# Retention's query blocks set by transfers, context's high parts moved between engines, and a layer norm read from PSUM, in a two-layer decoder kernel

**Profile.** One profiled execution on the slowest core, in us unless ns is written; L12 is line 12 of the kernel. 1 busy time (PEld: TensorE's weight loads), 2 busy tenths in 40 slices (PEclk: granted clock), 3 DMA queues, 4 the chain that ended last, 5 costly groups with the idle time before them and its releaser, 6 DMA issues.

```text
span 2371.5 us, 36464 instructions
## 1 busy us (share of the span) xinstructions
PE 2140.3 (90%) x12528; PEld 1972.1 (83%) x12528; DVE 1048.1 (44%) x1707; ACT 960.9 (41%) x1667; POOL 803.0 (34%) x665
## 2 busy tenths in 40 slices
PE   5799999999878797789999999979999999999997
PEld 4788878888767676778788888869999999999987
DVE  7455656556555486346555556646500003000032
ACT  3355545455552354255554555532222223111141
POOL 0334333234445433343323333222222222222234
PEclk9899999999779787999999999979999999999999
DMA  4455445445311100464544554311111111111123
GB/s 162 126 151 143 129 130 152 116 131 141 116 57 32 47 0 18 138 174 123 152 132 116 143 150 122 106 47 60 62 63 59 56 61 62 62 61 54 62 73 98
DMA packets 131162, 230.57 MB, mean 97 GB/s; under 512 B 40024, under 2 KB 84312, under 8 KB 130968
## 3 DMA queue, kind: packets, MB, share of 16 engines
q1 hardware_dynamic: 131096, 229.71, 33.4%
HBM read 174.12 MB, written 55.53 MB: 97 GB/s over the span
## 4 chain that ended last, share of the span: by engine, by line
PE 55%; DVE 4%; POOL 3%; ACT 3%; issue 2%; DMA 1%; SPq 0%; POOLq 0%; DVEq 0%; ACTq 0%
PE psS L319 11%; PE psS L321 11%; PE psS L320 11%; PE psO L1736 3%; PE psJ L319 2%; PE psJ L320 2%; PE psJ L321 2%; PE psT L319 2%; PE psT L320 2%; PE psT L321 2%; PE psS L1695 1%; PE psT L1722 1%; POOL cT_lo L544 1%; PE psO L319 1%; PE psS L1722 1%
## 5 line engine op out<-in xcount | busy, mean ns | idle before, releaser
L741 POOL TENSOR_TENSOR fw_lo<-raw,fw_hi 128x1024 fp32r<-128x1024 f32 x96 | 236.5, 2464 | 550.3 <-ACT fw_hi L1019 550.3
L319 PE MATMUL psS<-hid_hi,fw_hi 128*128 128x400 f32 x1152 | 397.8, 345 | 3.5 <-DVE hid_lo L1622 3.0
L321 PE MATMUL psS<-hid_hi,fw_lo 128*128 128x400 f32 x1152 | 398.9, 346 | 0.0
L320 PE MATMUL psS<-hid_lo,fw_hi 128*128 128x400 f32 x1152 | 398.5, 346 | 0.0
L556 POOL TENSOR_TENSOR pT<-p,pT 128x600 fp32r<-128x600 f32 x128 | 188.7, 1474 | 608.5 <-ACT pT L837 607.2
L1213 DVE TENSOR_REDUCE psS<-psS 100x1 f32<-100x722 f32 x256 | 234.7, 917 | 228.3 <-PE psS L1695 227.9
L319 PE MATMUL psJ<-cT_hi,wk_hi 128*128 128x362 f32 (+1 forms) x512 | 191.5, 374 | 92.3 <-POOL cT_lo L544 53.5
L1622 DVE TENSOR_TENSOR hid_lo<-h_act,hid_hi 128x800 fp32r<-128x800 f32 x32 | 38.9, 1281 | 530.1 <-ACT hid_hi L1108 530.1
L319 PEld LDWEIGHTS psS<-hid_hi,fw_hi 128*128 128x128 f32 x1152 | 217.1, 188 | 7.1 <-DVE hid_lo L1622 4.7
L321 PEld LDWEIGHTS psS<-hid_hi,fw_lo 128*128 128x128 f32 x1152 | 218.4, 190 | 0.0
L320 PEld LDWEIGHTS psS<-hid_lo,fw_hi 128*128 128x128 f32 x1152 | 217.0, 188 | 0.0
(11 more groups left out here) (306 smaller groups left out, 4530.5 us busy)
## 6 DMA issues: line engine op xcount, KB each, us to landing
kS<-k_parts SPq DMA_DIRECT2D x384, 180.5 KB
raw<-ffn_dram SPq DMA_DIRECT2D x96, 512.0 KB, 3.4
k_parts<-kst SPq DMA_DIRECT2D x64, 362.0 KB, 3.3
k_parts<-kst SPq DMA_DIRECT2D x64, 360.0 KB, 2.9
ctx_raw<-ctxT_dram SPq DMA_DIRECT2D x32, 361.0 KB, 3.8
qS<-q_parts SPq DMA_DIRECT2D x192, 50.0 KB, 2.5
q_parts<-qst SPq DMA_DIRECT2D x16, 400.0 KB, 2.7
ctx_late<-ctxT_dram SPq DMA_DIRECT2D x14, 362.0 KB, 4.4
```

The costliest lines, as they stand in the source:

```text
L319: nc.tensor.matmul(out, st[0], mv_[0], start=first, stop=False)
L320: nc.tensor.matmul(out, st[0], mv_[1], start=False, stop=False)
L321: return nc.tensor.matmul(out, st[1], mv_[0], start=False, stop=last)
L741: nc.gpsimd.tensor_tensor(fw.lo[:, e, :], raw[:, e, :], fw.hi[:, e, :], ALU.subtract)\
```

**Timings so far.**

| what | value |
|---|---|
| median of three runs | 2371.09 us |
| profiled execution, its time and its span | 2373.31 us, 2371.5 us |
| TensorE matmuls busy | 2140.3 us (90%) |
| VectorE, ScalarE, GpSimd busy | 1048.1 (44%), 960.9 (41%), 803.0 us (34%) |
| mean granted TensorE clock | 0.937 |
| TensorE's share of the chain that ended last | 55% |
| a low part of half a context chunk on GpSimd | 0.95 us |
| load of chunks 2 and 3, issue to landing | 4.4 us |
| 240 to 600 us, attention 0: TensorE busy, granted clock | 331.29 of 360 us, 0.96 |
| 860 to 920 us, retention: TensorE busy, granted clock | 58.19 of 60 us, 0.84 |

**Task.**

```python
x = _layernorm(x + _L0_attn_ref(x, lmlg, theta, last_conv_init))        # long convolution
x = _layernorm(x + _L0_xattn_ref(x, ctx_1024, Wq, bq, Wk, bk, Wv, bv, Wo, bo))  # 16 heads, 722 keys
x = _layernorm(x + _L0_ffn_ref(x, U1, V1, b1, U2, V2, b2))              # low rank, gelu
x = _layernorm(x + _L1_attn_ref(x, Wq, Wk, Wv, Wo, gn_weight, gn_bias)) # retention
x = _layernorm(x + _L1_xattn_ref(x, ctx_1024, mask, Wq, Wkv, Wproj, bproj))
x = _layernorm(x + _L1_ffn_ref(x, w1_w, ..., w3_s))                     # 512-2048-2048-2048-512

def _L1_attn_ref(x, Wq, Wk, Wv, Wo, gn_weight, gn_bias):
    q, k, v = (proj(Wq), proj(Wk), proj(Wv))        # 16 heads of 32
    q, k = _apply_rope(q, cos, sin), _apply_rope(k, cos, sin)
    qk = jnp.einsum('bhtd,bhsd->bhts', q, k) * (1.0 / np.sqrt(DH)) * decay[None]
    out = jnp.einsum('bhts,bhsd->bhtd', qk, v)      # then a norm per head, and Wo
```

**Modification.**

1. Retention: ScalarE and VectorE split a batch's queries at full width (128 partitions) into a new tile `qs`, and eight transfers in SBUF set the parts into `qbd`. They are issued on the SyncE queue, ahead of the loads for the second cross attention.
2. Attention: all four high parts of the second context half are made on ScalarE, right after pair 4's even probabilities; GpSimd makes the four low parts before its job for pair 4's odd probabilities, not after it.
3. Convolution: no copy to SBUF; statistics and result are read from PSUM, in four banks; the transposes back, their splits and the first query products are interleaved with the norm. The query products use two banks instead of four. The norm's counter `ln_y` moves by one group of eight.

```diff
+        qs = pair("qs", [P, C, T])
...
+        conv_bank = [psO[:, :], psJ[:, :], psT[:, 0:KA], psT[:, KA:2 * KA]]
...
+        q_bank = [bank4[1], bank4[3]]
...
-            sp.wait_ge(R.rope, R_UNITS)
+            def query_blocks(b):
+                wait_apart(sp, R.q_low, b + 1)
+                wait_apart(sp, R.s_mm, C * b)
+                for dst, src in ((qbd.hi, qs.hi), (qbd.lo, qs.lo)):
+                    for j in range(G):
+                        r = slice(HD * j, HD * (j + 1))
+                        sp.dma_start(dst[r, :, j, :].bitcast(fp32), src[r, :, :].bitcast(fp32)).then_inc(R.q_ready, 16)
...
             context(1, 0)
...
                     for t in range(PAIRS):
                         if t == 4 and not last:
-                            half_own(b + (NB - 1) * L, 2)
-                            half_own(b + (NB - 1) * L, 3)
+                            for c in range(C):
+                                half_lo(b + (NB - 1) * L, c, 1)
                         odd_probs_lo(L, b, t)
...
-                        if t == 4 and not last:
-                            for c in range(C):
-                                half_lo(b + (NB - 1) * L, c, 1)
...
                         even_probs(b, t)
+                        if t == 4 and not last:
+                            for c in range(C):
+                                half_hi(L, b + 1, c, 1)
...
-                        if t in (2, 4) and not last:
-                            half_hi(L, b + 1, 0, t // 2 - 1)
-                            half_hi(L, b + 1, 1, t // 2 - 1)
+                        if t == 2 and not last:
+                            half_hi(L, b + 1, 0, 0)
+                            half_hi(L, b + 1, 1, 0)
...
+                wait_apart(act, R.q_ready, 32 * G * b)
+                nc.scalar.activation(qs.hi[:, :, :], qk[0][:, :, ts], ACT.Copy).then_inc(R.q_hi, 1)
                 wait_apart(act, R.s_mm, C * b)
-                for j in range(G):
-                    r = slice(HD * j, HD * (j + 1))
-                    last = nc.scalar.activation(qbd.hi[r, :, j, :], qk[0][r, :, ts], ACT.Copy)
-                last.then_inc(R.q_hi, 1)
...
-                for j in range(G):
-                    r = slice(HD * j, HD * (j + 1))
-                    last = nc.vector.tensor_tensor(qbd.lo[r, :, j, :], qk[0][r, :, ts], qbd.hi[r, :, j, :],
-                                                   ALU.subtract)
-                last.then_inc(R.q_ready, 1)
+                nc.vector.tensor_tensor(qs.lo[:, :, :], qk[0][:, :, ts], qs.hi[:, :, :], ALU.subtract).then_inc(R.q_low, 1)
...
-                dve.wait_ge(ln_y, LN_CONV + b + 1)
-                norm_stats(LN_CONV + b, b % 2, y[:, b % 2, :])
-                if b >= 1:
-                    norm_apply(LN_CONV + b - 1, (b - 1) % 2, y[:, (b - 1) % 2, :], b - 1)
...
+            def conv_norm(b):
+                dve.wait_ge(ln_in, LN_CONV + b + 1)
+                norm_stats(LN_CONV + b, b % 2, conv_bank[b % 4][0:T, :])
+
+            def conv_apply(b):
+                norm_apply(LN_CONV + b, b % 2, conv_bank[b % 4][0:T, :], b)
...
+                if b >= 3:
+                    transposed_lo(LN_CONV + b - 3, b - 3)
```

More of the change, by code:

```diff
@@ L210, in decoder_kernel @@
         rk, rv = pair("rk", [P, C, D]), pair("rv", [P, C, D])
+        cos_at = top[0]
         cosx, sinx = at("cosx", [P, 2, HALF], fp32), at("sinx", [P, 2, HALF], fp32)
+        top[0] = cos_at
+        qs = pair("qs", [P, C, T])
         top[0] = shared_end
@@ L233, in decoder_kernel @@
         bank4 = [t[:, i:i + KA] for i in (0, KA) for t in psS]
+        conv_bank = [psO[:, :], psJ[:, :], psT[:, 0:KA], psT[:, KA:2 * KA]]
         def tx_at(n):
-            return (bank4[2 + n % 2] if n // NB == LN_FFN0 // NB else bank4[n % 4])[:, 0:C * T]
+            if n // NB == LN_CONV // NB:
+                return bank4[n % 2 * 2][:, 0:C * T]
+            if n // NB == LN_FFN0 // NB:
+                return bank4[2 + n % 2][:, 0:C * T]
+            return bank4[n % 4][:, 0:C * T]
+        q_bank = [bank4[1], bank4[3]]
         nraw = psS[0][0:T, KEYS + 2 * T:KEYS + 2 * T + 2]
@@ L260, in sems @@
             return namedtuple("Sems", names)(*[sem(prefix + n) for n in names.split()])
-        A = sems("att_", "ctx_in0 ctx_in1 more_in late_a late_b ctx_hi ctx_even ctx_odd half_hi half_own half_lo k_mm k_hi k_lo kd_out0 kd_out1 ks_in0 ks_in1 ks_in2 ks_in3 v_mm v_hi v_lo "
+        A = sems("att_", "ctx_in0 ctx_in1 more_in late_a late_b ctx_hi ctx_even ctx_odd half_hi half_lo k_mm k_hi k_lo kd_out0 kd_out1 ks_in0 ks_in1 ks_in2 ks_in3 v_mm v_hi v_lo "
                          "q_mm q_hi q_lo q_out0 q_out1 qs_in0 qs_in1 qs_in2 qs_in3 s_mm maxed nm_hi nm t_mm rows_set st_mm exped pt_hi lo_even lo_odd pv_mm "
@@ L266, in decoder_kernel @@
         F = sems("ffn0_", "p_mm p_hi p_lo h_mm h_act h_hi h_lo acc_mm q_hi q_lo")
-        R = sems("ret_", "tables_in q_mm q_raw rot_mm cos sin rope zero kb_hi k_ready x_ready q_hi q_ready v_mm v_hi "
+        R = sems("ret_", "tables_in q_mm q_raw rot_mm cos sin rope zero kb_hi k_ready x_ready q_hi q_low q_ready v_mm v_hi "
                          "v_lo s_mm decayed p_hi p_lo pv_mm g_sum g_mean g_dev g_sq g_sum2 g_eps g_root g_norm to_mm "
@@ L492, in _ @@
             blocks("ro", 0, 2)
-            sp.wait_ge(R.rope, R_UNITS)
+            def query_blocks(b):
[5 more added lines that the diff above has]
+                        sp.dma_start(dst[r, :, j, :].bitcast(fp32), src[r, :, :].bitcast(fp32)).then_inc(R.q_ready, 16)
+            sp.wait_ge(R.zero, 2)
+            query_blocks(0)
+            with nc.sync.Fori(1, NB) as b:
+                query_blocks(b)
             context(1, 0)
@@ L537, in half_lo @@
             def half_lo(n, c, i):
[L539 to L542, removed]
+                wait_apart(pool, A.half_hi, 8 * n + 4 * i + c + 1)
                 src, hi, lo = half_part(c, i)
                 nc.gpsimd.tensor_tensor(lo, src, hi, ALU.subtract).then_inc(A.half_lo, 1)
[L546 to L550, removed]
             def odd_probs_lo(L, b, t):
@@ L590, in shift, with add_bias @@
                   .then_inc(A.shift, 1)
[L592 to L596, removed]
+            def add_bias(L, b, n, done):
+                if not (isinstance(n, int) and n == NB):
+                    wait_apart(pool, ln_y, n - NB)
+                nc.gpsimd.tensor_tensor(resid[:, 0, :], x_res[:, b, :], rows[:, :], ALU.add).then_inc(done, 1)
             def split_ffn0(n):
@@ L614, in batch @@
                                 half_lo(b + (NB - 1) * L, c, 0)
-                        if t == 4 and not last:
-                            for c in range(C):
-                                half_lo(b + (NB - 1) * L, c, 1)
                         if t == 6:
-                            add_bias(L, b, None, base + b, A.resid_done)
+                            add_bias(L, b, base + b, A.resid_done)
                         if L == 0 and last and t - 1 in FFN0_AT:
@@ L778, in half_hi @@
                 else:
-                    act.wait_ge(A.late_a, 16 * (n + 1))
+                    act.wait_ge((A.late_a, A.late_b)[i], 16 * (n + 1))
                 if c == 0:
@@ L783, in half_hi, with query_hi @@
                 nc.scalar.activation(hi, src, ACT.Copy).then_inc(A.half_hi, 1)
[L785 to L796, removed]
+            def query_hi(L, u):
+                n = 2 * C * L + u
+                act.wait_ge(A.q_mm, n + 1)
+                if u >= 2:
+                    act.wait_ge((A.q_out0, A.q_out1)[u % 2], 16 * (n // 2))
+                dst, src = qst[:, u % 2, 0, :], q_bank[u % 2][:, 0:HALF]
+                if L == 0:
+                    nc.scalar.activation(dst, src, ACT.Identity, bias=col("bq", u % C)).then_inc(A.q_hi, 1)
+                else:
+                    nc.scalar.activation(dst, src, ACT.Copy).then_inc(A.q_hi, 1)
             def keys_hi(L, b, g, i):
@@ L937, in _ @@
                 values_hi(0, 0, j)
[L938 to L944, removed]
+            values_hi(0, 0, 4)
+            transposed_hi(LN_CONV, 0)
+            transposed_hi(LN_CONV + 1, 1)
+            values_hi(0, 0, 5)
+            for b in range(2, 5):
                 transposed_hi(LN_CONV + b, b)
             act.wait_ge(A.mask_out, 16)
-            queries_hi(0)
+            for u in range(2 * C):
+                query_hi(0, u)
+                if u < 3:
+                    transposed_hi(LN_CONV + 5 + u, 5 + u)
             for i in range(2):
@@ L1047, in _ @@
             act.wait_ge(R.rope, R_UNITS)
-            act.wait_ge(R.zero, 2)
             operands_hi(0)
@@ L1076, in _ @@
                 values_hi(1, 0, j)
-            queries_hi(1)
+            for u in range(2 * C):
+                query_hi(1, u)
             for i in range(2):
@@ L1185, in keys_lo, with query_lo @@
                     nc.vector.tensor_tensor(lo, psJ[:, 0:kn], hi, ALU.subtract).then_inc(A.k_lo, 1)
[L1187 to L1195, removed]
```

(107 more changed lines are left out.)

**Forecast.** TensorE was taken to set the pace in attention, source of almost all the effect: 2371 - 52 (wait) - 14 (half clock) + 12 (new waits) - 7 (convolution) - 3 (retention) = 2307 us, between 2285 and 2342.

**Outcome.** Run time went down by 3.8%.

The kernel takes a median of 2284.16 us (2279.42 to 2287.41, four runs) against 2374.13 us for the kernel before (four runs on the same chip): a ratio of 0.962, 95% interval 0.9591 to 0.9648.

The account below looks back on a forecast made before the run.

Parts of the forecast that it names:

- The main cause: Attention: almost all of the effect, as TensorE waits once a batch for context's low parts, which GpSimd could begin earlier.
- The wait itself: Attention: TensorE's wait for the second half's low parts goes, about 3.7 us a batch, 52 us in 14 batches.
- The half clock behind the wait: Attention: part of some 3 us at half clock goes too, perhaps 1 us a batch, 14 us.
- The part given back: Attention: 10 to 15 us of the gain lost again to waits that come next; 12 us in the sum.
- Convolution: Convolution's norm: without the copy and with four banks, queries begin at half; 7 us saved.
- Retention: Retention: one subtraction instead of four quarter-width ones relieves VectorE; worth 3 us, with the eight transfers hidden.
- The way to slower: Attention: second half's transfer comes late, ScalarE stalls 1.8 us a batch for 14 batches; about 2396 us, slower 0.02.

**Why the forecast had the right cause and too small a gain.**

**The main cause.** The gain comes from the order of GpSimd's work in attention. Before, it first waited for pair 4's odd probabilities and then made the low parts of the context's second half, for which TensorE stood idle 3.6 to 3.7 us in each of 14 batches. With the low parts ahead of that wait, and the high parts they need made earlier, the attention part alone brought 2375.7 down to 2290.2 us, the order alone, with GpSimd's own two copies kept, to 2293.0 us; and the full change with the old order of GpSimd took 2371.7 us. TensorE's waits for these low parts fell from 53.5 to 3.1 us.

**Where the sum went wrong.** The forecast gain was 64 us, the measured one 90 us. Of the 26 us between them, some 15 are a half-clock term that was taken at half its size, and 12 are a loss from new waits that did not come.

**The wait itself: right.** The forecast took 52 us off for it; TensorE's idle time in front of these matmuls fell by 50.4 us. GpSimd was to have the first two low parts 2.85 us after ScalarE's even probabilities; it had them after 2.75 us (317.44 to 320.19 us).

**The half clock behind the wait: the term that was mis-sized.** The forecast counted "perhaps 1 us a batch, 14 us". It rested on one batch, in which TensorE ran at half clock for about 3 us behind the wait, and took only a part of that. That batch was one of the four mildest of twelve: in the other eight TensorE ran at half clock for 4.9 to 6.2 us, and the average is 4.7 us. With the wait filled by 20 useless matmuls and all else as before, the kernel took 2347.1 instead of 2375.7 us: the half clock cost 28.6 us, 2.0 a batch. The Trainium skill, TensorE: Matmul & The Clock Gate, section "HAM oscillation — how this bites in real kernels", describes this pattern for a wait for data in every round of a loop, after which each round starts slow, and counts half of the slowed time as lost. The traces here agree: the clock is 0.96 in six batches with the wait, 1.00 without it and 1.00 with it filled, and half of 4.7 us is 2.4 us, near the 2.0 us that filling the wait gave back.

**The part given back: it did not come.** The forecast took 10 to 15 us back for waits that would come next. A batch became 5.95 us shorter, more than the 3.6 us of idle time and the 2.0 us of the clock together, and the waits of matmuls that remain in a steady batch are each 0.7 us or less, as before. The forecast named no row for this term. Without it and with the measured wait and clock terms the sum would have been 2371 - 50 - 29 - 7 - 3 = 2282 us, with the 3 us for retention still in it, which no run shows.

**Convolution: right by the traces.** Forecast 7 us. The first query product starts at 65.03 instead of 74.56 us; as the transposes and splits of the last sequences now stand between the query products, the last query part is 7.6 us earlier (88.1 instead of 95.7 us), and attention starts 7.0 us earlier, at 99.4 instead of 106.4 us. In the three traces with the new convolution it starts at 96.2 to 99.4 us, in the four with the old one at 104.8 to 106.4 us. No kernel was run with the convolution alone, and the times of whole kernels are less clear: convolution and retention, 10 us in the forecast, gave 4.0 us (1.4 to 7.6) where GpSimd kept its old order.

**Retention: the forecast gain does not show.** The forecast gave 3 us and held that the eight transfers would hide in about 6 us. VectorE was relieved as expected: 86.3 us busy from first to last scores became 73.6. But the transfers go out one by one, 4 in 2.52 us, and each lands 2.0 us after its start, so that in the last batch the chain from the end of the split (854.4 us) to the last landing (about 861.2 us) is 6.8 us, and the scores start at 861.30 us. TensorE waited 6.4 us for them in all, where it had waited 5.0 us once for the keys' low part; its waits for the probabilities' low parts fell from 8.2 to 4.4 us; and from first to last scores retention took 114.5 instead of 113.4 us, longer, not shorter; 113.0 to 113.5 us in all five kernels without the transfers. Without the retention part the kernel took 2286.3 us, with it 2284.2 us, measured against kernels before of 2372.3 and 2374.1 us: the intervals of the ratios overlap, and its worth for the whole kernel stays open within several microseconds either way. The middle of the kernel, from the first split of the low-rank product to the first queries of attention 1, took 302.7 us before and 305.7 us after, but 304.6 to 306.6 us in the four other kernels with the old retention, so its 3 us cannot be laid to the change.

**The way to slower: it did not come.** The load of the second half of the context's chunks 2 and 3 was to land too late for ScalarE. The 4.4 us that the forecast took for it are the median of the first half's load (4.8 us after the change); the second half's takes 3.9 us in both kernels. After the change it is issued at 311.13 and wanted at 318.14 us in the batch shown, since ScalarE first makes the two parts that do not need it. In the whole kernel ScalarE waits only once for a load of these chunks, 2.5 us in the first batch, for the first half (1.8 us before the change).

**What to carry to other kernels.**

When the pacing engine waits on a helper, look at what the helper itself waited for just before: a job that nobody needs yet, queued ahead of the one that is needed, is the cheapest thing to move. And price a periodic idle time of TensorE by what follows it too: here 3.6 us of waiting cost 5.6 to 6 us a batch, since half clock came behind it each time; look at the granted clock in several rounds, not one, as the round that the forecast was read from was a mild one. A transfer in place of a vector instruction frees the engine but adds its queue and its landing to the chain; eight small ones in a row made about 7 us.

**What the hardware showed that was not expected.**

Useless work made the kernel faster: 20 matmuls thrown away in each of 14 batches, 3.50 us each time, took 28.6 us off, as TensorE then ran at 2.4 GHz where it had been granted 1.2 GHz. The length of the half-clock stretch behind one and the same wait of 3.6 to 3.7 us differed from batch to batch, from 2.9 to 6.2 us, and the batches differ with it: 69.8 or 69.9 us where it is about 3 us, 70.6 to 71.1 us where it is longer. Without the wait the batches of the first attention are all 64.5 to 64.7 us.
